# GRU inside a four-layer block on one core: the state's high half from one scan, 36 recurrent products a step in place of 60, and a loop body of 128 steps in place of 32

**Profile.** The page is one execution under the profiler, slowest core; times in us unless marked ns, Lnnn a source line. Parts: engine busy times, 40 slices in busy tenths (PEclk is TensorE's granted clock), DMA queues, the critical chain, the costliest instruction groups (busy, mean ns, idle before and its releaser), DMA issues. The chain is left out here.

```text
span 2747.0 us, 97905 instructions
## 1 busy us (share of the span) xinstructions
PE 2337.7 (85%) x40107; PEld 1950.3 (71%) x40123; DVE 1573.5 (57%) x8310; ACT 899.4 (33%) x2671; POOL 9.3 (0%) x6
## 2 busy tenths in 40 slices
PE   6457797269289999999999999999899996899999
PEld 3223223158078888888888888888677774899999
DVE  4564443654566666666666666666455445445554
ACT  1435565443522222222222222222111112455554
POOL 0000000100000000000000000000000000000000
PEclk9768898689555555555555555555799998899999
DMA  2000000100100000000000000000000001000000
GB/s 83 0 6 1 0 0 0 40 0 0 42 7 11 12 11 11 11 12 11 11 8 12 11 11 11 12 11 4 1 1 0 0 0 62 31 31 31 1 6 26
DMA packets 22210, 37.12 MB, mean 14 GB/s; under 512 B 4132, under 2 KB 18596, under 8 KB 21800
## 3 DMA queue, kind: packets, MB, share of 16 engines
q1 hardware_dynamic: 21800, 31.23, 3.5%
HBM read 29.13 MB, written 2.10 MB: 11 GB/s over the span
## 5 line engine op out<-in xcount | busy, mean ns | idle before, releaser
L1195 PE MATMUL gate_sums<-kept_parts,u_parts 128*128 128x4 f16 x12288 | 607.3, 167 | 57.2 <-issue 49.3
L1195 PE MATMUL gate_sums<-fresh_parts,u_parts 128*128 128x4 f16 x12288 | 579.8, 166 | 0.1
L1195 PEld LDWEIGHTS gate_sums<-kept_parts,u_parts 128*128 128x128 f16 x12288 | 486.2, 104 | 115.3 <-issue 51.8
L1195 PEld LDWEIGHTS gate_sums<-fresh_parts,u_parts 128*128 128x128 f16 x12288 | 486.0, 104 | 0.5 <-DVE fresh_parts L1362 0.2
L1241 ACT ACTIVATE gates<-gate_sums 128x8 f32<-128x8 f32 x512 | 91.0, 178 | 540.0 <-PE gate_sums L1195 540.0
L1195 PE MATMUL gate_sums<-reset_parts,u_parts 128*128 128x4 f16 x6144 | 263.9, 168 | 0.3 <-DVE reset_parts L1348 0.2
L1348 DVE TENSOR_TENSOR reset_parts<-gates,states 128x8 f16<-128x8 f32 x512 | 85.7, 167 | 260.9 <-ACT gates L1241 260.9
L1195 PEld LDWEIGHTS gate_sums<-reset_parts,u_parts 128*128 128x128 f16 x6144 | 231.8, 105 | 0.9 <-DVE reset_parts L1348 0.5
L1864 DVE TENSOR_TENSOR hidden_low<-activated,hidden_high 128x340 fp32r<-128x340 f32 (+1 forms) x208 | 107.0, 515 | 196.1 <-ACT activated L1762 195.8
L1177 PE MATMUL gate_sums<-x_parts,w_x_parts 128*128 128x64 bf16 x2376 | 188.4, 237 | 0.0
L1762 ACT ACTIVATE hidden_high<-ps,e_b 128x340 fp32r<-128x340 f32 (+1 forms) x208 | 113.8, 547 | 185.1 <-PE ps L1730 185.1
(11 more groups left out here) (384 smaller groups left out, 4430.0 us busy)
## 6 DMA issues: line engine op xcount, KB each, us to landing
e_weights_sb<-in_l SPq DMA_DIRECT2D x10, 1024.0 KB, 7.4
next_weights<-in_l SPq DMA_DIRECT2D x32, 224.0 KB, 2.5
x_tokens<-in_x SPq DMA_DIRECT2D x1, 2048.0 KB, 12.0
ff_out<-in_l SPq DMA_DIRECT2D x2, 1024.0 KB, 6.3
w_ada_sb<-in_l SPq DMA_DIRECT2D x1, 1536.0 KB, 6.5
out_t<-xt SPq DMA_DIRECT2D x4, 340.0 KB, 2.8
w_qkv_sb<-in_l SPq DMA_DIRECT2D x1, 768.0 KB, 13.4
bias_ada<-in_l SPq DMA_DIRECT2D x1, 768.0 KB, 10.0
```

Source lines behind the costliest of these rows:

```text
L1195: mm = pe.matmul(out[:, m, :], U[:, u, k, w], parts[:, part, k, :], start=False, stop=last, skip_group_check=True)
```

**Starting point.**

| | before |
|---|---|
| median of 3 runs | 2746.09 us (2744.41 to 2747.89) |
| span of the profiled execution | 2747.0 us |
| PE busy, whole span | 2337.7 us (85%), 40107 matmuls |
| DVE busy, whole span | 1573.5 us (57%), 8310 instructions |
| ACT busy, whole span | 899.4 us (33%), 2671 instructions |
| the copy of the last state at the end of the loop body (L1375) | 16 times, first at 842.2 us, last at 1916.9 us |
| 842.00 to 914.00 us: granted TensorE clock | 0.50 |
| 842.00 to 914.00 us: PE / DVE / ACT busy | 67.86 / 48.49 / 17.08 us of 72.00 |
| kept products (L1195), idle before | 57.2 us, of it 49.3 us issue |

**Computes.**

```python
x = x + gru(cond_1024, x, W_z, U_z, C_z, b_z, W_r, U_r, C_r, b_r, W, U, C, b)

def step(h, xs):
    xzt, xrt, xht = xs                       # x @ W of this step
    z = sigmoid(xzt + h @ U_z + vz)          # v = video @ C + b
    r = sigmoid(xrt + h @ U_r + vr)
    hh = tanh(xht + r * h @ U + vh)
    h_new = (1.0 - z) * h + z * hh
    return h_new, h_new
```

**Patch.** The GRU's state keeps an entry of three numbers, and a scan over the entries (state = factor * state - term) gives z*tanh + (1-z)*h in one instruction, from z, tanh and (z-1)*h. It runs twice: with a float16 output, which is the state's high half, and with a float32 output, the state; their difference is the low half. A like scan makes the low half of r*h from r, the state's two halves and the rounded high half. The products of U with the state's high and low half are taken once: 12 for r, 12 for z, 12 for the candidate. VectorE has six operations a step for this. The loop body has 128 steps; the states of a 32-step block are added to x during the block after it, those of the last block at the end of the body. U's third for the candidate has its sign turned.

```diff
-                        pe.wait_ge(ka_ready, at)
-                        share(r_out, 1, (KP, 0))
-                        pe.wait_ge(za_ready, at)
-                        share(r_out, 1, (ZP, 0))
-                        pe.wait_ge(kb_ready, at)
-                        share(r_out, 1, (KP, 1))
-                        pe.wait_ge(zb_ready, at)
-                        share(r_out, 1, (ZP, 1), True).then_inc(r_mm, 1)
-                        for value in ((KP, 0), (ZP, 0), (KP, 1)):
-                            share(z_out, 0, value)
-                        share(z_out, 0, (ZP, 1), True).then_inc(z_mm, 1)
-                        pe.wait_ge(ra_ready, at)
-                        share(n_out, 2, (RP, 0))
-                        pe.wait_ge(rb_ready, at)
-                        share(n_out, 2, (RP, 1), True).then_inc(n_mm, 1)
+                        pe.wait_ge(hh_ready, at)
+                        share(r_out, 1, 0, HIGH, "high")
+                        share(r_out, 1, 1, HIGH, "high")
+                        share(z_out, 0, 0, HIGH, "high")
+                        pe.wait_ge(hl_ready, at)
+                        share(r_out, 1, 0, LOW, "low")
+                        share(r_out, 1, 1, LOW, "low", True).then_inc(r_mm, 1)
+                        share(z_out, 0, 1, HIGH, "high")
+                        share(z_out, 0, 0, LOW, "low")
+                        share(z_out, 0, 1, LOW, "low", True).then_inc(z_mm, 1)
+                        pe.wait_ge(x0_ready, at)
+                        share(n_out, 2, 0, X0, "high")
+                        share(n_out, 2, 1, X0, "high")
+                        pe.wait_ge(rl_ready, at)
+                        share(n_out, 2, 0, RLOW, "low")
+                        share(n_out, 2, 1, RLOW, "low", True).then_inc(n_mm, 1)
...
-                with dve.Fori(0, S // N) as i:
-                    for s in range(N):
+                with dve.Fori(0, S // BODY) as i:
+                    for s in range(BODY):
...
                         dve.wait_ge(r_ready, at)
                         dve.wait_ge(h_ready, at)
-                        dve.tensor_tensor(RP[:, 0, :, :], G[:, 1, :, :], old, ALU.mult).then_inc(ra_ready, 1)
-                        dve.tensor_tensor(RH[:], G[:, 1, :, :], old, ALU.mult).then_inc(rh_ready, 1)
-                        dve.wait_ge(rh_ready, at)
-                        dve.tensor_tensor(RP[:, 1, :, :], RH[:], RP[:, 0, :, :], ALU.subtract).then_inc(rb_ready, 1)
-
+                        dve.scalar_tensor_tensor(X0, third(R3, 2), -1.0, old, ALU.mult, ALU.mult).then_inc(x0_ready, 1)
+                        dve.wait_ge(hl_ready, at)
+                        dve.wait_ge(x0_ready, at)
+                        dve.tensor_tensor_scan(RL[:], R3[:], HP[:, 2:2 + 2 * B * 3], 0.0, ALU.mult, ALU.subtract).then_inc(rl_ready, 1)
                         dve.wait_ge(z_ready, at)
-                        dve.tensor_tensor(ZH[:], G[:, 0, :, :], old, ALU.mult).then_inc(zh_ready, 1)
-                        dve.tensor_scalar(pairs(ZS[:], 1), G[:, 0, :, :], factor_h, None, ALU.mult).then_inc(zs_ready, 1)
-                        dve.wait_ge(zh_ready, at)
-                        dve.tensor_tensor(KP[:, 0, :, :], old, ZH[:], ALU.subtract).then_inc(ka_ready, 1)
-                        dve.wait_ge(zs_ready, at)
-                        dve.tensor_tensor(pairs(NK[:], 1), old, ZH[:], ALU.subtract).then_inc(keep_ready, 1)
-
+                        dve.scalar_tensor_tensor(third(N3, 2), third(Z3, 2), 1.0, old, ALU.subtract, ALU.mult).then_inc(keep_ready, 1)
                         dve.wait_ge(n_ready, at)
-                        dve.tensor_tensor(ZP[:, 0, :, :], pairs(ZS[:], 1), pairs(NK[:], 0), ALU.mult).then_inc(za_ready, 1)
-                        dve.tensor_tensor(ZN[:], pairs(ZS[:], 1), pairs(NK[:], 0), ALU.mult).then_inc(zn_ready, 1)
                         dve.wait_ge(keep_ready, at)
-                        dve.tensor_tensor(KP[:, 1, :, :], pairs(NK[:], 1), KP[:, 0, :, :], ALU.subtract).then_inc(kb_ready, 1)
-                        dve.wait_ge(zn_ready, at)
-                        dve.tensor_tensor(ZP[:, 1, :, :], ZN[:], ZP[:, 0, :, :], ALU.subtract).then_inc(zb_ready, 1)
-                        dve.tensor_tensor_scan(new, ZS[:], NK[:], 0.0, ALU.mult, ALU.add).then_inc(h_ready, 1)
+                        dve.tensor_tensor_scan(HP[:, 0:2 * B * 3], Z3[:], N3[:], 0.0, ALU.mult, ALU.subtract).then_inc(hh_ready, 1)
+                        dve.tensor_tensor_scan(new, Z3[:], N3[:], 0.0, ALU.mult, ALU.subtract).then_inc(h_ready, 1)
+                        dve.wait_ge(hh_ready, at + 1)
+                        dve.wait_ge(h_ready, at + 1)
+                        dve.tensor_tensor(LOW, third(new, 2), HIGH, ALU.subtract).then_inc(hl_ready, 1)
...
+                        elif block and s % N in (13, 15):
+                            add_states(block - 1, s % N // 14)
```

More of the change, by code:

```diff
@@ L1088, in gru @@
         ones = sb("ones_row", [1, P])
-        scales = sb("scales", [P, 4])
+        scales = sb("scales", [P, 5])
         Cv = sb("c_v_sb", [P, 2, 3 * D])
@@ L1095, in gru @@
         pick = sb("pick_batch", [B, CH, B], BF16)
[L1097 to L1107, removed]
+        HS = sb("states", [P, 8 * CH + 1, 2 * B * 3])
+        HP = sb("state_parts", [P, 2 * B * 3 + 4], F16)
+        RL = sb("reset_low", [P, 2 * B * 3], F16)
+        R3 = sb("reset_factors", [P, 2 * B * 3])
+        Z3 = sb("scan_factors", [P, 2 * B * 3])
+        N3 = sb("scan_terms", [P, 2 * B * 3])
         WN = sb("next_weights", [P, 2, NEXT // 2])
@@ L1116, in gru @@
         r_ready, z_ready, n_ready = sem("r_ready"), sem("z_ready"), sem("n_ready")
[L1117 to L1120, removed]
+        x0_ready, rl_ready, keep_ready = sem("x0_ready"), sem("rl_ready"), sem("keep_ready")
+        hh_ready, hl_ready = sem("hh_ready"), sem("hl_ready")
         h_ready = sem("h_ready")
@@ L1123, in gru, with third @@
         next_in, next_split = [sem("next_in_0"), sem("next_in_1")], sem("next_split")
-        N = 2 * CH
+        N, BODY = 2 * CH, 8 * CH
         SUMS, SMALL, LARGE = 2.0 ** 6, 2.0 ** 3, 2.0 ** 14
         EXPONENT = 0x7F800000
-        def pairs(ap, n):
-            return ap.rearrange("p (k b n) -> p k b n", b=B, n=2)[:, :, :, n]
+        def third(ap, n):
+            return ap[:, n:n + 2 * B * 3 - 2:3].rearrange("p (k b) -> p k b", b=B)
+        HIGH, LOW, X0, RLOW = third(HP, 2), third(HP, 3), third(HP, 4), third(RL, 2)
         def gate(half, g):
@@ L1186, in _ @@
                     project(0, *piece)
[L1188 to L1196, removed]
-                    return mm
@@ L1199, in _, with share @@
-                with pe.Fori(0, S // N) as i:
-                    for s in range(N):
-                        half, t = s // CH, s % CH
-                        at = i * N + s + 1
+                def share(out, g, m, part, which, last=False):
+                    w = slice(g * D + m * P, g * D + m * P + P)
+                    for k in range(2):
+                        for u in range(2 if which == "high" else 1):
+                            mm = pe.matmul(out[:, m, :], U[:, u, k, w], part[:, k, :],
+                                           start=False, stop=last, skip_group_check=True)
+                    return mm
@@ L1203, in _ @@
+                with pe.Fori(0, S // BODY) as i:
+                    for s in range(BODY):
+                        half, t = s // CH % 2, s % CH
+                        at = i * BODY + s + 1
                         z_out, r_out, n_out = (gate(half, g)[:, t, :, :] for g in range(3))
-                        pe.wait_ge(ka_ready, at)
-                        share(r_out, 1, (KP, 0))
-                        pe.wait_ge(za_ready, at)
-                        share(r_out, 1, (ZP, 0))
-                        pe.wait_ge(kb_ready, at)
@@ L1222, in _ @@
                         if t == FIRST:
-                            pe.wait_ge(x_split, i * 8 + half * 4 + 8)
+                            pe.wait_ge(x_split, i * (BODY // CH * 4) + s // CH * 4 + 8)
                         if t >= FIRST:
@@ L1233, in _ @@
                 act.wait_ge(u_scale, 1)
-                act.activation(U[:, 0, :, :], Uf[:], ACT.Copy, scale=scales[:, 1:2]).then_inc(u_part, 1)
+                act.activation(U[:, 0, :, 0:2 * D], Uf[:, :, 0:2 * D], ACT.Copy, scale=scales[:, 1:2])
+                act.activation(U[:, 0, :, 2 * D:], Uf[:, :, 2 * D:], ACT.Copy, scale=scales[:, 4:5]).then_inc(u_part, 1)
                 act.wait_ge(w_part, 2)
                 act.activation(Wx[:, 1, :, :], Wf[:], ACT.Copy).then_inc(w_part, 1)
[L1237 to L1245, removed]
+                with act.Fori(0, S // BODY) as i:
+                    for s in range(BODY):
+                        half, t = s // CH % 2, s % CH
+                        act.wait_ge(r_mm, i * BODY + s + 1)
+                        act.activation(third(R3, 2), gate(half, 1)[:, t, :, :], ACT.Sigmoid, scale=1.0 / SUMS).then_inc(r_ready, 1)
```

(67 more changed lines are left out.)

**After the run.** New time over old: 1.0053, so slower.

The changed kernel takes 2761.93 us (2760.70 to 2763.57, 4 runs) against 2746.99 us before (2744.41 to 2751.09, 4 runs): 1.0053 times as long, 95% interval 1.0039 to 1.0068. It is slower, by 15 us.

The account below looks back on a forecast made before the run. The prediction took the GRU's chain of 512 dependent steps as the bound, with no engine full inside a step. It summed 2746 - 28 - 6 - 40 + 2 = 2674 us, 2645 to 2712 eight times in ten.

Parts of the forecast that it names:

- shorter ordinary steps: Chain from tanh to tanh in the GRU: each step 0.05 to 0.06 us shorter, 26 to 31 us over 512 steps.
- the steps that also carry condition products: GRU steps with condition products, held to be bound by TensorE before the change: some 6 us more saved.
- the loop: Ends of the loop body, about 3.3 us each beyond an ordinary step: sixteen become four, saving 12 x 3.3 = 40 us.
- set-up: The kernel's set-up: claimed to grow by about 2 us.
- the 24 matmuls: Matmuls removed from each GRU step (z products, kept share): mostly behind the chain, so their loss alone gives little.
- the granted clock: TensorE's clock in the GRU: expected to stay at 0.50, since the work gets thinner.
- a scan of 24 elements: VectorE scan in each step: put at 0.20 us, from the 183 ns of a scan of 16.
- The risk named on the other side: Strided or float16 scans some 0.1 us longer, three on the chain: 100 us in all, kernel about 2800 us; slower: 0.06.

**Why the prediction was wrong.**

The prediction was 2674 us, faster, and at most 2712; measured was 2761.93 us, slower than 2746.99 us by 0.53%. The prediction was a sum: 28 us less for shorter ordinary steps, 6 less for the steps that also carry condition products, 40 less for the loop, 2 more for set-up.

The main cause is two second waits. Before the scan for the low half of r*h, and before the subtraction for the state's low half, the changed kernel waits for two semaphores, and each time the operation starts 0.28 us after the one it depends on instead of 0.21. With one wait in each place, and nothing else altered, the changed kernel took 2692.09 us: 69.8 us of its time are these two waits, 0.136 us a step over 512 steps. With only the one before the scan for the low half of r*h taken away it took 2725.58 us. Added to the kernel before, at one place, a second wait made that kernel 27.8 us slower (2774.94 us).

What the prediction said of the places in an ordinary step, and what the timelines show (the 0.41 and 0.97 are its 0.49 and 1.02 of before, less 0.08, the second with 0.03 added for the scan):

| in an ordinary step, us | before | predicted | measured | with one wait in both places |
|---|---|---|---|---|
| tanh to the first operation that uses it | 0.26 | 0.21 | 0.21 | 0.21 |
| tanh to the operation for the last low part of the state | 0.53 | 0.55 | 0.62 | 0.55 |
| tanh to the r sigmoid | 1.10 | 1.09 | 1.16 | 1.10 |
| r sigmoid to the operation for the low half of r*h | 0.49 | 0.41 | 0.50 | 0.43 |
| r sigmoid to the next tanh | 1.02 | 0.97 | 1.07 | 1.00 |
| step | 2.12 | 2.06 | 2.23 | 2.10 |

- The step that failed is the claim that an ordinary step becomes 0.05 to 0.06 us shorter (2.12 to 2.06 us), 28 us in all. It became 0.11 us longer, 58 us in all. The forecast took the start of an operation from the start of the one it depends on by a time that holds where there is one wait between them (0.19 us in the kernel before), at two places that have two waits (0.28 us). The second waits were no term of the sum. They account for 0.13 of the 0.17 us of error.
- The same term was also too large without them. With one wait in both places an ordinary step is 0.013 us shorter than before, 7 us in all and not 28. Of the 0.05 us that were to be saved between the r sigmoid and tanh, 0.01 to 0.02 came: the scan for the low half of r*h starts at 0.43 us and not at 0.41, and tanh follows it after 0.57 us and not after 0.56. Between tanh and the r sigmoid nothing was saved.
- That the 24 matmuls lay mostly behind the chain fits: with the second waits out of the way the step is as good as unchanged with 36 products in place of 60, while TensorE's matmuls in the whole kernel fell from 40107 to 27835. It is not shown by itself, since no run took the matmuls away and left VectorE's operations as they were.
- That the granted clock would stay at 0.50 was right: it is 0.50 in the GRU in both kernels, the lower level of 1.2 GHz.
- That the loop gives 40 us was right. With a body of 32 steps the changed kernel took 2803.73 us, 41.8 us more than with 128. In the traces, the 15 steps between bodies cost 50 us beyond ordinary ones before, and the 3 of the changed kernel cost 9.
- That steps with condition products give 6 us was about right: in the kernel before they were among the steps of up to 2.18 us, and what such steps had beyond 2.12 us came to about 8 us. With one wait in both places they are no longer than the others.
- The set-up was to grow by 2 us. No growth shows: the first r sigmoid comes at 774.3 us before and at 771.3 us after.
- That a scan of 24 elements costs 0.20 us was nearly right (0.182 with a float32, 0.208 with a float16 output). The risk named on the other side, a scan 0.1 us longer, did not come; the cost came from another place, which the prediction did not look at.
- The sum, read from the two traces, from the first r sigmoid to the last tanh: 58 us more for the ordinary steps, 41 less between the bodies, 8 less for the steps with condition products, and 7 more for a few late starts (the last section) give 16 us; this stretch took 1141.8 us before and 1158.4 us after. With one wait in both places the same parts are 7, 40 and 8 us less and no late starts, 55 in all; measured from 2746.99 to 2692.09 us, 54.9.

The Trainium skill, "VectorE: DVE Perf Modes", section "The DRAIN you can't avoid", reports eight tensor_copy operations that took 13.88 us with a semaphore after each and with one after the last alone, and says that the semaphore costs nothing extra there. On the small operations of this case it does not hold. In the trace of the kernel before, two products with no wait between them start 0.09 us apart, and a subtraction that waits for the second starts 0.19 us after it; with two waits it is 0.26 us.

**What to carry to other kernels.**

In a chain of small dependent operations, count the waits ahead of each one, not only the operations. On VectorE here, a second wait behind the engine's own result was worth 0.07 us each time, although the other one implied it; over 512 steps such a place cost 28 to 36 us, where the longer loop body brought 42. Take a start-to-start time for a sum only from a place with the same number of waits. Taking away matmuls that the chain does not wait for moved the step by 0.01 us here; look at the starts along one step before counting instructions.

**What the runs showed of the hardware that was not expected.**

- A second wait holds back only some operations. In the changed kernel the product r*h waits for the r gate and for the state, and it starts 0.22 us after the sigmoid; in the kernel before an operation with a single wait (z times the state) started 0.21 us after its sigmoid. Where the operation waits long for another engine, the second wait is free; where it follows its own engine's result, it costs 0.07 us.
- The trace shows where the second wait goes. Each of the four places with two waits in the changed kernel has an instruction of its own on VectorE's sequencer (DVEq), at the line of the wait that is written second, once a step and 21 ns long:

```profile
L1359 DVEq EVENT_SEMAPHORE  x512: 21/21/21, 766.7 to 1928.2; - x171
L1362 DVEq EVENT_SEMAPHORE  x512: 21/21/21, 771.8 to 1929.1; - x171
L1367 DVEq EVENT_SEMAPHORE  x512: 21/21/21, 772.1 to 1929.5; - x171
L1371 DVEq EVENT_SEMAPHORE  x512: 21/21/21, 772.9 to 1930.3; - x171
```

  With one wait in both places those of L1362 and L1371 are gone. At these two costly places the wait written second is the one for the result just before, which comes last. At the two free ones (L1359 before the product r*h, L1367 before the high half's scan) the wait written second had held for long: the operation starts 0.60 and 0.47 us after this instruction (medians). So it may be that the separate wait costs only when it is itself the late one. The two waits written in the other order would tell; no run tried it, and whether the number or the order of the waits makes the cost stays open.
- At the costly places the start comes much later in a few steps. In 16 of the 512 steps of the changed kernel one of the two starts is at 0.63 to 0.67 us instead of 0.28, as here in its timeline:

```profile
1082.43 0.18 DVE L1360 SCALAR_TENSOR_TENSOR state_parts<-reset_factors,states 128x8 f16<-128x8 f32 x1 [0.35 <-ACT reset_factors L1238]
1083.08 0.21 DVE L1363 TENSOR_TENSOR_SCAN reset_low<-reset_factors,state_parts 128x24 f16<-128x24 f32 x1 [0.47 <-DVE state_parts L1360]
```

  Such a step takes 2.6 us. It is not chance: the late starts fall on the same four steps of the body in each of its four passes. Counted along VectorE's queue in the trace, waits and register operations included, neighbouring late starts within a body lie 128, 384 or 640 instructions apart. In the kernel before with a second wait added they lie 256 apart, 32 of them, and with the wait before the scan for the low half of r*h taken away 1024, 8 of them: each time a multiple of 128. With one wait in both places, and in the kernel before, no step has one at these operations. The 16 make 6 to 7 us of the 70 us above. They are tied to a place in the program; by what, no run shows.
